# The product of probabilities and values, split by sequence over the two row halves of the array

**Profiler page.** One profiled execution on the slowest core, in us unless ns is written; L12 is line 12 of the kernel. 1 busy time (PEld: TensorE's weight loads), 2 busy tenths in 40 slices (PEclk: granted clock), 3 DMA queues, 4 the chain that ended last, 5 costly groups with the idle time before them and its releaser, 6 DMA issues. The chain is left out here.

```text
span 1588.5 us, 25547 instructions
## 1 busy us (share of the span) xinstructions
PE 1430.2 (90%) x8660; PEld 810.9 (51%) x8660; DVE 1032.4 (65%) x2159; ACT 515.2 (32%) x1257; POOL 550.4 (35%) x331
## 2 busy tenths in 40 slices
PE   7599797988778999999989999997599989999998
PEld 4355444544355666566656666664244443444443
DVE  5724426353477777777777777771683988779793
ACT  4121211212323333333333334331000165747382
POOL 0605115060043333333233334330500247556483
PEclk9799898998999999999999999998899999999999
DMA  8123140321211001100110000007734100000000
GB/s 296 55 96 143 59 178 20 109 108 67 77 60 46 33 26 40 53 26 26 53 53 26 26 27 27 26 26 247 184 122 142 54 0 1 27 0 26 0 27 27
DMA packets 63464, 105.09 MB, mean 66 GB/s; under 512 B 4153, under 2 KB 37689, under 8 KB 60857
## 3 DMA queue, kind: packets, MB, share of 16 engines
q1 hardware_dynamic: 63416, 104.49, 19.4%
HBM read 79.31 MB, written 25.17 MB: 66 GB/s over the span
## 5 line engine op out<-in xcount | busy, mean ns | idle before, releaser
L838 POOL TENSOR_TENSOR hd_rotated<-hd_products 64x512 f32<-64x512 f32 x64 | 112.9, 1764 | 466.0 <-DVE hd_products L1023 466.0
L182 PE MATMUL psum<-hd_xt_hi,hqk_hi 128*128 128x512 f16 x512 | 198.7, 388 | 5.4 <-DVE hd_xt_lo L993 5.4
L183 PE MATMUL psum<-hd_xt_lo,hqk_hi 128*128 128x512 f16 x512 | 197.7, 386 | 0.0
L184 PE MATMUL psum<-hd_xt_hi,hqk_lo 128*128 128x512 f16 x512 | 197.2, 385 | 0.0
L1339 POOL TENSOR_TENSOR ff_part<-ff_part 128x512 f32<-128x512 f32 x88 | 127.6, 1465 | 97.8 <-DVE ff_part L1466 97.3
L1368 PE MATMUL psum<-ff_xt_hi,gu 128*128 128x512 f16 x352 | 133.9, 380 | 8.7 <-DVE ff_result L1504 3.3
L182 PE MATMUL psum<-hd_wv_hi,hd_xt_hi 128*128 (+1 forms) x512 | 139.6, 273 | 2.2 <-DVE hd_wv_lo L998 2.2
L183 PE MATMUL psum<-hd_wv_lo,hd_xt_hi 128*128 (+1 forms) x512 | 139.6, 273 | 0.0
L184 PE MATMUL psum<-hd_wv_hi,hd_xt_lo 128*128 (+1 forms) x512 | 139.6, 273 | 0.0
L1369 PE MATMUL psum<-ff_xt_lo,gu 128*128 128x512 f16 x352 | 133.4, 379 | 0.0
L338 POOL TENSOR_SCALAR w_rows<-w_rows 128x2048 f32<-128x2048 f32 x8 | 42.9, 5364 | 249.1 <-DMA w_rows<-in_head_weights_dram 248.7
(11 more groups left out here) (172 smaller groups left out, 2978.9 us busy)
## 6 DMA issues: line engine op xcount, KB each, us to landing
xa_kv<-in_ctx_dram SPq DMA_DIRECT2D x32, 512.0 KB, 4.3
w_rows<-in_head_weights_dram SPq DMA_DIRECT2D x12, 1024.0 KB, 9.5
z_scratch<-hd_z_hi SPq DMA_DIRECT2D x32, 256.0 KB, 2.2
z_scratch<-hd_z_lo SPq DMA_DIRECT2D x32, 256.0 KB, 2.3
w_rows<-z_scratch SPq DMA_DIRECT2D x8, 1024.0 KB, 8.0
mg_codes<-_ffn_gate_up_packed_dram SPq DMA_DIRECT2D x4, 1408.0 KB
xn<-in_x_dram SPq DMA_DIRECT2D x4, 1024.0 KB, 7.5
xa_x<-in_x_dram SPq DMA_DIRECT2D x4, 1024.0 KB, 5.3
```

Of the source, the lines that this page charges most:

```text
L182: pe.matmul(out, lh, rh, start=(first and i == 0), stop=False)
L183: pe.matmul(out, lh, rl, start=False, stop=False)
L184: last = pe.matmul(out, ll, rh, start=False, stop=(final and i == k - 1))
L838: pool.tensor_tensor(rotated[0:HALF, w, 0, :], products[0:HALF, w, 0, :], products[0:HALF, w, 2, :], ALU.subtract)
```

**Starting point.**

| what | value |
|---|---|
| median of three runs | 1588.79 us |
| profiled execution: its span | 1588.5 us |
| TensorE busy (matmul) | 1430.2 us, 90% of the span |
| VectorE busy | 1032.4 us, 65% |
| ScalarE busy | 515.2 us, 32% |
| GpSimd busy | 550.4 us, 35% |

**Reference program.**

```python
scores = jnp.einsum('bqnd,bknd->bnqk', Q, K) / math.sqrt(d_head)
causal = jnp.tril(jnp.ones((T, T), dtype=bool))
scores = jnp.where(causal[None, None], scores, -jnp.inf)
probs = jax.nn.softmax(scores, axis=-1)
z = jnp.einsum('bnqk,bknd->bqnd', probs, V)     # T = 64, d_head = 128
out = jnp.einsum('bqnd,ndm->bqm', z, W_O) + b_O
```

**Change tried.** Each product is split in two by sequence: keys 0 to 63 of a block in the upper 64 rows of the array, keys 64 to 127 in the lower 64, each writing to its own bank of PSUM. `probs_t` becomes 128 x 64 per head and block, without the zeros, and one ScalarE instruction fills it instead of two. The two halves of z of a head lie in two neighbouring banks, so the second head's z moves to banks 4 and 5, which the scores and the transposes use; TensorE waits at the end of a step until it has been evicted. So that a half's four sequences follow each other, the load of the tile puts sequences 0 to 3 into partitions 0 to 63 and sequences 4 to 7 into partitions 64 to 127, in two DMAs.

```diff
+def seqs_of(rows, first, n):
+
+    return rows[bass.ds(first + n * (TILE // 2), TILE // 2), :].rearrange("(i q) d -> q i d", q=S)
...
-                    sp.dma_start(xn[:, :, :], rows_of(x1_rows, 0, TILE)).then_inc(x_loaded, 16)
+                    for n in range(2):
+                        sp.dma_start(xn[n * S:(n + 1) * S, :, :], seqs_of(x1_rows, 0, n)).then_inc(x_loaded, 16)
...
-        probs_t = sb("probs_t", [P, 2, TT, P], F32)
+        probs_t = sb("probs_t", [P, 2, TT, S], F32)
...
-            "att": [("scores", 4), ("probs", 5), (("z", 0), 0), (("z", 1), 1)],
+            "att": [("scores", 4), ("probs", 5), (("z", 0), 0), (("z", 1), 4)],
+            "beside": [("beside_z", 1)],
...
+        def psum_of_z(h):
+            return psum[:, 4 * h:4 * h + 2, 0:TILE // 2]
+
+        def by_half(z):
+            return z.rearrange("p (n c) -> p n c", n=2)
...
                         banks.wait_room(pe, s.runs_z, unit)
+                        if h == 0:
+                            banks.wait_room(pe, s.runs_z, "beside_z")
                         for i in range(TT):
-                            last = pe.matmul(psum_of(unit)[:, i * P:(i + 1) * P], v[:, i, h * DH:(h + 1) * DH], probs_t[:, h, i, :],
-                                             start=True, stop=True)
+                            for n in range(2):
+                                keys = slice(n * S, (n + 1) * S)
+                                last = pe.matmul(psum[:, banks.bank(unit) + n, i * S:(i + 1) * S], v[keys, i, h * DH:(h + 1) * DH],
+                                                 probs_t[keys, h, i, :], start=True, stop=True, skip_group_check=True)
...
+                if s.att:
+                    banks.wait_moved(pe, s.runs_z, ("z", 1))
+                    pe.nop(nofuse=True)
...
-                    for n in range(2):
-                        keys = slice(n * S, (n + 1) * S)
-                        turned = psum_of("probs")[keys, :].rearrange("p (i h q) -> p h i q", h=2, q=S)
-                        last = act.activation(probs_t[keys, :, :, keys], turned, ACT.Copy)
-                    banks.moves(last, "probs")
+                    turned = psum_of("probs").rearrange("p (i h q) -> p h i q", h=2, q=S)
+                    banks.moves(act.activation(probs_t[:, :, :, :], turned, ACT.Copy), "probs")
...
-                        act.activation(z_hi[:, h, :], psum_of(("z", h)), ACT.Identity,
+                        act.activation(by_half(z_hi[:, h, :]), psum_of_z(h), ACT.Identity,
...
-            dve.memset(probs_t[:, :, :, :], 0.0).then_inc(zeros_set, 1)
...
-                        banks.moves(dve.scalar_tensor_tensor(z_lo[:, h, :], psum_of(("z", h)), bias_v[:, bass.ds(s.pair * 2 + h, 1)],
-                                                             z_hi[:, h, :], ALU.add, ALU.subtract), ("z", h))
+                        banks.moves(dve.scalar_tensor_tensor(by_half(z_lo[:, h, :]), psum_of_z(h), bias_v[:, bass.ds(s.pair * 2 + h, 1)],
+                                                             by_half(z_hi[:, h, :]), ALU.add, ALU.subtract), ("z", h))
```

More of the change, by code:

```diff
@@ L604, in tile @@
                 move_ctx(0)
-                dve.wait_ge(x_loaded, t * 16 + 32)
+                dve.wait_ge(x_loaded, t * 16 + (48 if last_tile else 32))
                 layernorm(dve, t + 1, xn, xn, stat, ln_step, xn_ready)
@@ L731, in heads_phase @@
         low_top_ready, exp_done, inv_done, probs_ready = sem("low_top_ready"), sem("exp_done"), sem("inv_done"), sem("probs_ready")
-        zeros_set = sem("zeros_set")
         z_hi_done, first_z_loaded = sem("z_hi_done"), sem("first_z_loaded")
@@ L741, in psum_of @@
             return psum[:, banks.bank(unit), :]
-        def rows_of(first):
-            return x1_rows[bass.ds(first, TILE), :].rearrange("(b p) d -> p b d", p=P)
+        def psum_of_z(h):
+            return psum[:, 4 * h:4 * h + 2, 0:TILE // 2]
+        def by_half(z):
+            return z.rearrange("p (n c) -> p n c", n=2)
         class Step:
@@ L819, in step @@
                     sp.nop(nofuse=True)
-                    sp.dma_start(xn[:, :, :], rows_of(t * TILE + TILE)).then_inc(x_loaded, 16)
+                    for n in range(2):
+                        sp.dma_start(xn[n * S:(n + 1) * S, :, :], seqs_of(x1_rows, t * TILE + TILE, n)).then_inc(x_loaded, 16)
                 for h in range(2):
@@ L977, in _ @@
             act.wait_ge(bias_scaled, 2)
-            act.wait_ge(zeros_set, 1)
             def on_the_side(t, last_tile):
@@ L1050, in step @@
                     t = s.first_of
-                    dve.wait_ge(x_loaded, t * 16 + 16)
+                    dve.wait_ge(x_loaded, t * 32 + 32)
                     layernorm(dve, t, xn, xn, stat, ln_step, xn_ready, parts=(1,))
```

**Predicted.** The prediction took TensorE, which hardly stands still, and the products' weight loads as the bound: loads about as now, plus 0.1 to 0.2 us for shape changes and 0.1 us for instructions, +0.2 us x 32 = +6 us, 1595 us, range 1569 to 1615.

**After the run.** New time over old: 1.0056, so slower.

The kernel with the change takes 1598.35 us (median of 9 runs, 1594.06 to 1601.38), the kernel before in the same rounds 1588.17 us (1583.9 to 1593.45): a ratio of 1.0056, 95% interval 1.0039 to 1.0073. The change makes the kernel slower by 0.6%, some 9 us; the two medians lie 10.2 us apart.

A forecast was written before the change was run, and what follows sets the result against it.

The forecast's parts named there:

- the weight loads: Products of probabilities and values: each row half still takes 16 loads of 128 columns, about the time the block takes now.
- The size of the block's loss: Block of products of probabilities and values, per step: +0.2 us x 32 = +6 us.
- The loads: Value loads of the products, the halves loading side by side: 16 x 108 ns = 1.73 us per step.
- The doubled instructions: Products of probabilities and values, 32 records in place of 16: 0.1 us added per step.
- The two changes of the array's shape: Either side of the block of products: 0.1 to 0.2 us added per step for both sides.
- The rival: Block of products: loads aren't the limit, it runs at the scores' pace, 0.6 us less per step, 1570 us; faster 0.29.
- the new wait on the second head's eviction costs nothing: TensorE's wait at the step's end: no cost, as the eviction ends at 716.80, before 717.58.
- room for a shorter block: Second head's eviction: its slack of 0.78 us allows the rival's block, 0.6 us shorter per step.

**Why the prediction was right, and the step of it that missed.**

The prediction was 1595 us, slower, with +0.2 us a step; the kernel measured 1598.35 us, 0.56% above the kernel before (0.39 to 0.73%).

**The main cause is the weight loads.** The split leaves their pace as it was, a load of 128 columns every 0.112 us in each row half, so there is no gain to set against its costs. The prediction held that splitting a product over two row halves saves nothing, since each half still loads 128 columns of values 16 times per step. That held. A load of 64 rows by 128 columns measured 188 ns, one of 128 rows 192 ns, and in the change they start in pairs every 0.11 us, the pace of the single loads before. Runs that changed one quantity confirm it. With twice the moving columns the 32 records took 1.99 us in place of 1.93 us; with half the stationary columns (and with them tiles of 64 by 64) 1.08 us; with both sequences in one row half 3.72 us. So the halves do run side by side, and the loads set the pace. The Trainium skill, "TensorE: Matmul & The Clock Gate", section "LDWEIGHTS (loading the stationary operand)", makes a load's time go by its columns and not by its contraction rows; the 188 and 192 ns agree.

**The size of the block's loss** was put at +0.2 us a step and measured +0.25 us: 24 of the 31 distances from scores to scores grew by that much, 18 of them from 19.01 to 19.26 us, 6.1 us together. The total came out close, its terms did not. The loads were put at 1.73 us per step; at 0.112 us they take 1.79 us, as before. The doubled instructions were put at 0.1 us and show no cost: the records start in pairs, and from pair to pair it is 0.112 us, the pace of the single records before. The two changes of the array's shape were estimated at 0.1 to 0.2 us, and all 0.24 us of the loss lie at the two edges of the block: the array stands still for 0.09 us ahead of the first product, 0.05 us are added between the first pair and the second, and 0.10 us behind the last. That errors of both signs left 0.2 us near 0.25 us is in part luck. The Trainium skill, "TensorEngine Tiling (Array Packing)", section "Key Properties", has the array drain when its tiling mode changes; the 0.09 us ahead of the first product agrees.

**The rival**, that the products run at the pace of the scores, 1.08 us, did not happen, and the runs show why: the scores load 64 columns and the products 128. With 64 columns loaded, the products took just that 1.08 us. The factor of up to two that the Trainium skill, "TensorEngine Tiling (Array Packing)", section "Theoretical Speedup", states for a dimension of 64 or less is there in the array (3.72 us in one half, 1.93 us in two), but against a split that doubled the number of loads.

**The step that missed: "the new wait on the second head's eviction costs nothing".** At the end of a step TensorE now waits until VectorE has written out the second head's z. The price of nothing was read from one ordinary step, in which that eviction ends 0.78 us before TensorE is done. In the steps in which VectorE runs late, the scores wait for VectorE and GpSimd anyway, and there the eviction is the last to come. With that wait alone added to the kernel before, four steps grew by 0.65, 0.64, 0.62 and 0.94 us, 2.8 us in all. The 0.78 us were also counted in full as room for a shorter block: with half the stationary columns the block became 0.85 us shorter than in the change, and an ordinary step only 0.40 us, because by that trace the scores start 0.73 us after the eviction ends. Had the loads not been the limit, this wait would have taken about half of the gain of an ordinary step.

**What the prediction left out: the load of the tile.** Issued as two DMAs, it comes later. With it alone the layernorm's statistics waited 0.91 us in the first step of the second tile, and the first steps of the second and third tile grew by 0.99 and 0.85 us. In the four steps where the wait or the load acts, the two runs add up to 4.7 us; the kernel with everything but the split was 4.8 us longer there and the change itself 4.3 us. The kernel with everything but the split took 1594.0 us, 0.33% above the kernel before (0.14 to 0.53%); in its trace 1.6 us are one step at a lower clock, which the change's trace does not have. By the traces the change's loss from first to last scores, 10.8 us, is 6.1 us in the 24 steps, which the split makes, and 4.7 us in the seven steps at the tile boundaries, most of it from the wait and the load. So the direction was right by its main reason, the forecast of some +6 us (32 steps of 0.2 us) met the split's own 6.1 us (24 steps of 0.25 us), and more than 4 us of the size came from two places that the sum did not have.

Open: with the wait, the load or both added, the second steps of the first three tiles came out between 0.95 us shorter and 1.25 us longer than before (that of the second tile is 1.25 us longer with the load alone and 0.16 us shorter with the wait alone). The clock has a part in it: the mean granted clock of that step is 0.82 with the load alone and 0.87 before. Why it falls further there stays open. The rest of the program, after the last scores, took 512.0 us in the trace before and 508.6 us after, which is why the spans differ by 8.0 us and not by 10.8 us. In the other six traces it lies between 510.4 and 512.8 us; the change touches of it only the last step's products and evictions, and the cause of the 3.4 us stays open.

**What to carry to other kernels.**

Before a product of few keys is split over row halves, count the stationary columns: if each half must load as many columns as the whole did, and the streamed part is the shorter one, the halves run side by side and the time stays. The operand to cut is the one whose pace is the limit, here the loaded values (1.93 to 1.08 us with half of them). And a wait that one engine gets for a buffer is to be read in the latest step of the loop, not in the ordinary one: 0.78 us of slack in one was a loss of 0.6 to 0.9 us in another.

**What the runs showed of the hardware.**

- Loads of fp32 weights in the two row halves run side by side: the 32 loads of a block took 3.72 us in one half and 1.93 us in two. Within one half, the next load also runs beside the matmul before it: with 64 columns streamed per load, the products still start every 0.112 us, the pace of the loads; only between the first and the second it is 0.16 us.
- Where the shape of the tiles changes, TensorE stood still for 0.09 us ahead of the block, as it does ahead of the scores (0.09 us), and lost another 0.15 us at its edges. The first load no longer ran ahead beside the previous matmul (0.21 us ahead of the first product before, 2 ns after). No run took that cost away by itself.
- From the end of VectorE's eviction to TensorE's next matmul, through the wait and a no-operation, it was 0.73 us in an ordinary step of the kernel with half the stationary columns and 0.46 us in a boundary step of the change; from GpSimd's rotation to the scores before the change it was 0.15 us.
- After TensorE had stood still for 2.06 us, matmuls of 512 columns came every 0.43 us in place of 0.216 us for a while, and the step took 20.63 us (mean granted clock 0.92) in place of 19.01 us. In the change it stood still for 1.8 us ahead of the same step, and the granted clock stayed at 1.00.
